# Attention with experts: contexts of two key tiles in one stretch, maxima placed anew

**Trace summary.** The page is one execution under the profiler, slowest core; times in us unless marked ns, Lnnn a source line. Parts: engine busy times, 40 slices in busy tenths (PEclk is TensorE's granted clock), DMA queues, the critical chain, the costliest instruction groups (busy, mean ns, idle before and its releaser), DMA issues.

```text
span 861.4 us, 12085 instructions
## 1 busy us (share of the span) xinstructions
PE 817.8 (95%) x4184; PEld 495.1 (57%) x4184; DVE 485.0 (56%) x764; ACT 409.0 (47%) x606; POOL 553.9 (64%) x347
## 2 busy tenths in 40 slices
PE   6787889999999999999999999999999999999996
PEld 5454444555555554556888888755555555555543
DVE  5989677656556565653333333356556565655302
ACT  4442324555545555554443443445455555554552
POOL 2470643989999999991444445476849486584960
PEclk9996799999999999999999999999999999999998
DMA  9930000111111111113666776513102120000120
GB/s 242 168 109 2 2 0 8 42 42 48 57 36 54 37 52 42 48 38 114 193 191 191 199 202 195 148 34 63 34 6 39 26 49 17 14 13 3 39 60 27
DMA packets 62963, 62.07 MB, mean 72 GB/s; under 512 B 10551, under 2 KB 47287, under 8 KB 62871
## 3 DMA queue, kind: packets, MB, share of 16 engines
q1 hardware_dynamic: 48504, 43.54, 20.4%
q0 software_dynamic: 5696, 13.58, 6.2%
q10 hardware_dynamic: 8704, 4.20, 1.8%
HBM read 41.89 MB, written 18.88 MB: 71 GB/s over the span
## 4 chain that ended last, share of the span: by engine, by line
PE 84%; DVE 8%; DMA 4%; ACT 2%; issue 1%; SPq 1%; DVEq 0%; ACTq 0%
PE ps L1128 16%; PE ps L1142 14%; PE ps L1165 14%; PE ps L1129 13%; PE ps L1208 6%; PE ps L1199 6%; PE ps L1088 5%; DVE mcol L958 3%; DMA xg<-x_sorted 3%; PE ps L1054 2%; PE ps L1095 1%; PE ps L1191 1%; ACT probs L627 1%; PE ps L1022 1%; PE ps L1217 1%
## 5 line engine op out<-in xcount | busy, mean ns | idle before, releaser
L958 DVE TENSOR_REDUCE mcol<-ps 128x1 f32<-128x1024 f32 x256 | 312.9, 1224 | 210.2 <-PE ps L1165 209.7
L627 ACT ACTIVATE probs<-ps 128x1024 f32<-128x1024 f32 x256 | 260.1, 1024 | 271.0 <-PE ps L1129 267.6
L462 POOL TENSOR_TENSOR psum<-psum,probs 128x1024 f32<-128x1024 f32 x120 | 285.4, 2434 | 5.8 <-ACT probs L627 4.9
L1128 PE MATMUL ps<-q_hh,k_lh 128*128 128x512 f32 x512 | 221.6, 433 | 0.0
L1129 PE MATMUL ps<-q_l,k_h 67*128 67x512 f32 x512 | 205.4, 401 | 0.0
L1165 PE MATMUL ps<-k_lh,q_hh 128*128 128x512 f32 x512 | 172.5, 420 | 18.6 <-DVE mcol L958 14.6
L1128 PEld LDWEIGHTS ps<-q_hh,k_lh 128*128 128x128 f32 x512 | 98.2, 192 | 137.4 <-ACT probs L627 97.3
L462 POOL TENSOR_TENSOR psum<-probs 128x1024 f32<-128x1024 f32 x32 | 78.0, 2448 | 142.3 <-PE ps L1088 103.2
L1142 PE MATMUL ps<-probs,ckv 128*32 128x512 f32 x1024 | 138.9, 615 | 2.4 <-ACT probs L627 2.4
L487 POOL DMA_INDIRECT y_of_tokens<-y_out,dst_of x78 | 74.7, 958 | 97.5 <-DVE y_out L904 85.6
L1165 PEld LDWEIGHTS ps<-k_lh,q_hh 128*128 128x128 f32 x512 | 85.5, 197 | 68.5 <-issue 59.8
(11 more groups left out here) (143 smaller groups left out, 519.6 us busy)
## 6 DMA issues: line engine op xcount, KB each, us to landing
w_t<-w SPq DMA_DIRECT2D x39, 258.5 KB, 3.2
w_t<-w SPq DMA_DIRECT2D x39, 256.0 KB, 2.8
x_sorted<-zero_row SPq DMA_DIRECT2D x1, 5070.0 KB, 35.9
xg<-x_sorted SPq DMA_DIRECT2D x39, 130.0 KB, 2.8
stage<-x_normalised ACTq DMA_DIRECT2D x32, 128.0 KB, 2.2
acc<-y_of_tokens POOLq DMA_DIRECT2D x8, 512.0 KB, 6.0
packed_w<-reciprocals SPq DMA_DIRECT2D x15, 256.0 KB
acc<-x SPq DMA_DIRECT2D x4, 512.0 KB, 7.0
```

Source lines behind the costliest of these rows:

```text
L462: pool.tensor_tensor(psum[:, pair, :], before, probs[:, u % PROBS, :], ALU.add).then_inc(pool_added, 1)
L627: act.activation(probs[:, u % PROBS, :], sc[u % 2], ACT.Exp, scale=SCALE).then_inc(probs_ready, 1)
L958: dve.reduce_max(mcol[:, m // BLOCK % 2, m % BLOCK:m % BLOCK + 1], sc[1] if early_max(m) else mx, AX.X).then_inc(max_done, 1)
L1128: pe.matmul(sc[u % 2][:, here], k_lh[:, at:at + P], q_hh[:, q, :], start=True, stop=False)
```

**Starting point.**

- median of 3 runs: 857.12 us (855.18 to 857.61)
- the profiled execution's own time: 863.25 us
- its span in the trace: 861.4 us
- granted TensorE clock, mean: 0.973
- PE busy: 817.8 us (95%)
- DVE busy: 485.0 us (56%)
- ACT busy: 409.0 us (47%)
- POOL busy: 553.9 us (64%)
- chain that ended last: PE 84%, DVE 8%, DMA 4%, ACT 2%

**Reference program.**

```python
scores = jnp.einsum('bhsd,bhtd->bhst', q, k) * scale
attn = jax.nn.softmax(scores, axis=-1)
o = jnp.einsum('bhst,bhtd->bhsd', attn, v_c)
...
h = jax.nn.gelu(jnp.einsum('td,edf->tef', xf, w1) + b1, approximate=False)
y = jnp.einsum('tef,efd->ted', h, w2) + b2
out = jnp.einsum('ted,te->td', y, combine)
return x + attention(xn) + experts(xn)
```

**Change tried.**

`add_context` becomes `add_contexts`: it is called in every fourth slot, at the start of the slot u with u % 4 == 1 (and at the ends of the two halves), and adds two key tiles one after the other. In the four slots the maxima stand: at the end of the slot (u % 4 == 0), right behind the contexts ahead of both scores (1), between the two scores (2), at the end of the slot (3). Before, they stood behind both scores in even slots and between them in odd ones. ScalarE's copy of a finished block's contexts moves from slot 0 to slot 1.

```diff
-                if b > 0 and s == 0 and u != EXPERTS_AT:
+                if b > 0 and s == 1 and u != EXPERTS_AT + 1:
                     context_out(b - 1)
...
-            def add_context(u):
-                b, kt = u // BLOCK, u % BLOCK // 2
+            def add_contexts(u):
+                b = u // BLOCK
                 pe.wait_ge(probs_ready, u + 1)
...
+                for kt in (u % BLOCK // 2 - 1, u % BLOCK // 2):
+                    if kt == 0 and b > 0:
+                        pe.wait_ge(context_copied, b)
+                    for h in range(GROUP):
+                        unit = b * BLOCK + kt * 2 + h // 2
+                        last = pe.matmul(cx[h * DC:(h + 1) * DC, :], ckv[:, block_of(b)[0] * KT + kt, :],
+                                         probs[:, unit % PROBS, h % 2 * QC:(h % 2 + 1) * QC],
+                                         start=(kt == 0), stop=(kt == KT - 1))
+                    last.then_inc(context_added, 1)
...
             def slot(u):
+                if u % 4 == 1 and u > 4 and u != EXPERTS_AT + 1:
+                    add_contexts(u - 2)
+                if u + LEAD < UNITS and u % 4 == 1:
+                    maxima(u + LEAD)
                 if u >= 0 and u != EXPERTS_AT:
                     scores(u, 0)
-                if u >= 0 and u % 2 == 0 and u != EXPERTS_AT:
+                if u + LEAD < UNITS and u % 4 == 2:
+                    maxima(u + LEAD)
+                if u >= 0 and u != EXPERTS_AT:
                     scores(u, 1)
-                if u + LEAD < UNITS:
+                if u + LEAD < UNITS and u % 4 in (0, 3):
                     maxima(u + LEAD)
-                if u >= 0 and u % 2 == 1:
-                    scores(u, 1)
                 if aux_in_slot(u):
                     fill(aux_in_slot(u))
-                if u >= 2 and u % 2 == 0 and u != EXPERTS_AT:
-                    add_context(u - 1)
...
-                add_context(EXPERTS_AT - 1)
+                add_contexts(EXPERTS_AT - 1)
...
-            add_context(UNITS - 1)
+            add_contexts(UNITS - 1)
```

More of the change, by code:

```diff
@@ L1131, in scores @@
                     last.then_inc(scores_ready, 1)
-            def add_context(u):
-                b, kt = u // BLOCK, u % BLOCK // 2
+            def add_contexts(u):
+                b = u // BLOCK
                 pe.wait_ge(probs_ready, u + 1)
[L1137 to L1147, removed]
+                for kt in (u % BLOCK // 2 - 1, u % BLOCK // 2):
[7 more added lines that the diff above has]
+                    last.then_inc(context_added, 1)
+                    if b == NBLOCKS - 1 and kt >= added(b):
+                        if kt == added(b):
+                            pe.wait_ge(max_done, UNITS)
+                        last = sums_of(b, kt, mx, kt == added(b), False)
                 if u == UNITS - 1:
```

**After the run.** New time over old: 1.0164, so slower.

| | before | changed |
|---|---|---|
| median of 4 runs | 857.37 us (855.18 to 860.35) | 871.07 us (870.01 to 874.32) |
| ratio, 95% interval | | 1.0164 (1.0123 to 1.0205) |
| profiled execution, its own time | 863.25 us | 870.55 us |
| its span in the trace | 861.4 us | 868.7 us |
| granted TensorE clock, mean | 0.973 | 0.982 |

The kernel became 13.7 us slower. The two spans differ by 7.3 us only: the profiled execution of the kernel before was 5.9 us above its median, and in its start it was granted less clock (0.78 from 80 to 120 us, the changed kernel 0.87).

What follows compares the result with a forecast made beforehand. It took TensorE's issue to bound the attention slots, the maxima loop close behind: 14.6 blocks at +0.87 us gave +12.5, the last 22 slots saved about 2, so about +10 less slack: 865.5 us, range 855 to 872.

Steps and rivals of the forecast that it cites:

- The loop through the one maxima place: Attention slots: one pair of maxima's start to the next takes at least 2.03 us, 2.11 in a held chain.
- The balance of a block, +0.87 us: Per attention block: the groups' waits less the merge's savings, about +0.87 us, over 14.6 blocks with maxima +12.5.
- 0.30 us saved for each merged pair: Context stretches: one context costs 1.22 us, a further key tile 0.92, so merging saves 0.30, 64 times, 19 us.
- its waits: Plain group: 0.15 wait and 0.08 slip from slot 2's maxima to slot 3's, 0.39 and 0.08 to next slot 0's.
- the four groups of slots that the prediction lists: A block's groups of four slots: plain ones +0.40 us each, the one with the sums -0.1, slots 9 to 12 +0.15.
- the two plain groups: Plain groups of four slots in a block: each loses 0.70 us and saves 0.30, so +0.40 us.
- the one of slots 9 to 12: Group of slots 9 to 12 in a block: was held once already, so only +0.15 us.
- the one with the sums: Group of four slots with the sums: its second wait is covered, so it comes out at -0.1 us.
- the price of a further key tile inside a stretch: Inside a 32-column stretch: a further key tile costs 0.92 us, half of 1.83.
- The last 22 slots, which have no maxima: Kernel's end: 22 slots without maxima have no waits and save about 2 us.
- The sum, +8.4 us: Whole kernel: about +10 us, less what slack elsewhere takes, giving 865.5 us; slower by over 0.3% had chance 0.72.
- slack elsewhere: Elsewhere in the kernel: an unsized amount taken off the sum of about +10 us.

**Why the prediction was right in direction and block, and where its terms were off.**

The changed kernel is 13.7 us slower (871.07 for 857.37 us) because its uneven spacing of the maxima makes TensorE wait for VectorE's reductions: 2.55 us per block, of which the kernel before had 0.33, while the merged contexts save only 1.35.

**The loop through the one maxima place bounds the new order: right, and it is the main cause.** The kernel has one place for a pair of maxima; from one pair's start to the next VectorE's reduction (1.22 us) and the hand-overs take at least 2.03 to 2.11 us. The prediction said that two contexts put between two maxima leave too little work in the other gaps. The changed kernel's maxima start 2.06, 2.11 and 2.49 us apart. With half the columns left out of the reduction (0.69 us) those gaps fell to 1.87, 1.65 and 2.41 us, the block from 38.27 to 35.72 us and the kernel to 837.76 us. Waiting for the loop thus costs 2.55 us per block in the changed kernel; in the kernel before, by the same cut (37.40 to 37.07), 0.33.

**The balance of a block, +0.87 us: right as a balance, with both of its sides too small.** The measured block grew from 37.40 to 38.27, just the 0.87 that was forecast. It is the difference of the 2.55 of waits, the 0.33 that were there before and the 1.35 that the merge saves. The prediction had 0.30 us saved for each merged pair, 1.2 per block, where 0.34 was measured; its waits add up to some 2.3, with about 0.25 there before, so 2.05 more, where 2.22 was measured. That the two errors, 0.15 and 0.17 us, cancel is luck, and so is the last digit: the four groups of slots that the prediction lists add up to +0.85. The groups themselves came out near. In one block of each trace the maxima of slots 5, 9, 13, 1 and the next 5 start at 721.73, 730.23, 738.83, 747.98 and 759.13 us in the kernel before and at 727.31, 736.17, 745.01, 754.52 and 765.57 in the changed one. So the two plain groups grew by 0.36 us each (forecast 0.40), the one of slots 9 to 12 by 0.24 (0.15), and the one with the sums by -0.10 (-0.1). The waits were too small above all in slots 9 to 12, where the short reduction takes back 0.85 us and the forecast stands for some 0.70.

On the side of the saving the step that failed is the price of a further key tile inside a stretch: 0.92 us, read from two tiles of sums up to the full-width matmul behind them. Two context tiles start 1.86 us before the next matmul where one (720.16 to 721.15 us in the kernel before) takes 0.99 to 1.00, so the second costs 0.86. The two tiles of sums held the exit from the stretch too, which is paid once; the tile of sums in front of them, with no exit behind it, took 327.20 - 326.32 = 0.88 us:

```profile
326.32 1.07 PE L1088 MATMUL ps<-psum,packed_c 128*32 128x512 f32 x8
327.20 1.90 PE L1088 MATMUL ps<-probs,packed_c 128*32 128x512 f32 x16
```

The Trainium skill, page "TensorEngine Tiling (Array Packing)", section "Key Properties", says that a change of the tiling mode drains TensorE. The merge halves those changes around the contexts, and the 0.34 us per merged pair fits that rule; no run here shows the drain by itself.

**The last 22 slots, which have no maxima, were to give back 2 us: mis-sized.** Their stretch begins at the transpose in slot 10 of block 14, the first line before and the second in the changed kernel:

```profile
807.06 0.27 PE L1065 MATMUL ps<-packed_w,mcol 128*16 128x128 f32 x1
815.12 0.27 PE L1065 MATMUL ps<-packed_w,mcol 128*16 128x128 f32 x1
```

From there to the end the kernel before takes 861.4 - 807.06 = 54.34 us and the changed one 868.7 - 815.12 = 53.58, so 0.76 us came back. There the exponentials bind instead. Timeline of PE, changed kernel, from one context stretch of the last block to behind the next:

```profile
835.99 0.50 PE L1128 MATMUL ps<-q_hh,k_lh 128*128 128x512 f32 x1
...
837.73 0.40 PE L1129 MATMUL ps<-q_l,k_h 67*128 67x512 f32 x1
838.31 0.50 PE L1128 MATMUL ps<-q_hh,k_lh 128*128 128x512 f32 x1 [0.18 <-ACT probs L627]
...
840.05 0.39 PE L1129 MATMUL ps<-q_l,k_h 67*128 67x512 f32 x1
840.62 1.92 PE L1142 MATMUL ps<-probs,ckv 128*32 128x512 f32 x16 [0.18 <-ACT probs L627]
842.48 0.50 PE L1128 MATMUL ps<-q_hh,k_lh 128*128 128x512 f32 x1
```

Timeline of PE, before, one context and the scores in front of it:

```profile
831.45 0.51 PE L1128 MATMUL ps<-q_hh,k_lh 128*128 128x512 f32 x1
...
833.20 0.40 PE L1129 MATMUL ps<-q_l,k_h 67*128 67x512 f32 x1
833.78 1.06 PE L1142 MATMUL ps<-probs,ckv 128*32 128x512 f32 x8 [0.18 <-ACT probs L627]
834.77 0.51 PE L1128 MATMUL ps<-q_hh,k_lh 128*128 128x512 f32 x1
```

Four slots take 6.49 us (835.99 to 842.48) for twice 3.32 (831.45 to 834.77), so a merged pair is worth 0.15 us there instead of 0.34. TensorE waits for an exponential in front of most contexts in both kernels, and where a context was taken away from between two slots' scores the wait stays (838.31, 0.58 us behind the matmul before it).

**The sum, +8.4 us, against 13.7 measured.** The blocks give 12.7 us, the experts' stretch about 0.4 more than a block's growth, the end gives back 0.8: some 12.3. The prediction took off 2 us for the end, where 0.8 was measured, and some 2 more for "slack elsewhere", for which it had no row; no stretch that can be compared shows any. That is why the result came to lie near the upper end of its range (855 to 872). The remaining 1.4 us aren't settled: the first 140 us of the two traces can't be set side by side, since their granted clocks differ (before 0.78 and changed 0.87 from 80 to 120 us). They are less than the measurement tells apart: the ratio's interval is 10.5 to 17.6 us of 857.37, and the kernel before took 860.64 us, 3.3 more, when it ran again beside the experiments.

**Each half of the change alone costs far more than both together.** The merge alone, with the maxima in their old places, took 907.15 us, and the new places alone, with single contexts, 906.64, beside 860.64 for the kernel before. Each half alone opens a gap of about 3 us between two maxima somewhere and leaves one with too little work elsewhere. Together they come to 871.07: the new places do repair most of what the merge breaks, but cannot repair all. A gap that holds two contexts and a pair of maxima is 2.41 us even unheld, and three gaps of at least 2.03 beside it make 8.5 us, as much as the 8.5 that four plain slots took before. By this estimate, which no run tried, the merge has nothing to win in plain groups of slots wherever the maxima stand around it.

**What to carry to other kernels.**

Before grouping work on a saturated engine, list what it hands to others through a single buffer and the loop time of each hand-over (here 2.03 us): grouping makes the gaps uneven, and every gap below the loop time is a wait that the long gap does not pay back. That VectorE was busy for only 53% to 56% of the span in the four kernels with the full reduction says nothing of this; the distance from one start to the next, slot by slot, does. Shorten the loop first: a shorter reduction turned the same reordering from 1.6% slower to 1.4% faster (837.76 for 849.61 us). Here it left half of its columns out, so its result is not the layer's; how to make the full reduction shorter was not tried.

**What the runs showed of the hardware that was not expected.**

- A pair of full-width matmuls right behind a stretch of 32-column matmuls takes 0.73 us for 0.63 elsewhere, and the first scores matmul there takes 0.50 for 0.39, so about 0.1 us more for either. The scores matmul takes 0.50 behind one, two and three key tiles alike: the exit is paid once per stretch.
- VectorE's maximum over 1024 float32 columns of PSUM took 1.22 us and over 512 columns 0.69, so the further 512 columns cost 0.53 us, 1.04 ns each; if the first 512 cost as much, 0.16 us are fixed. The Trainium skill, page "VectorE: DVE Perf Modes", section "Why PSUM operands drop a tier", says that an operand in PSUM caps float32 at the base rate. No run here reads the same columns from SBUF, so the cap itself is not shown.
